# Two-part residual kernel: residual add by PSUM bank, loads one slot later, table loads a step sooner, four pairs' rows copied on chip

## What was changed

The add is made in two halves, one for each PSUM bank, each with its own semaphore step. A pair's load goes into the slot of the pair two back, so it is the pair six ahead. The kernel tables are stored and first loaded during step 6. Channels 0 and 1 take the rows of the last four pairs from SBUF, channel 2 is loaded in two parts, and the mask is made behind the first splits. All counts of `x1_ready` and `o_ready` double; `parts_of` gives the transfers that make up a channel's first load.

```diff
+        def parts_of(h):
+            return 6 if h < EARLY else 2 if h == EARLY else 1
...
             def stage1_step(i, first, last, midway=None):
                 if not first:
-                    at = offsets(i * NX + NX - 1, 1 if last else NX)
+                    at = offsets(i * NX + NX - 2, 2 if last else NX)
                 else:
-                    at = offsets(NX, NX - 1)
-                    at = (0, *at)
+                    at = offsets(NX, NX - 2)
+                    at = (0, 0, *at)
                 for s in range(NX):
                     if midway and s == 2:
                         midway()
                     p = i * NX + s
-                    sp.wait_ge(x1_ready, p + 1)
-                    if last and s == NX - 1:
+                    sp.wait_ge(x1_ready, 2 * p + 2)
+                    if last and s >= NX - 2:
                         for h in range(EARLY):
-                            copy_rows(h, PAIRS - 1, s)
+                            copy_rows(h, p, s)
                     store_x1(p, s)
-                    if not (last and s > 0):
-                        nxt = (s + NX - 1) % NX
-                        if not (first and s == 0):
-                            sp.wait_ge(x1_stored[nxt], 32 * (i + (1 if s > 0 else 0)))
-                            load_x(p + NX - 1, nxt)
-                            load_w(nxt, at[s])
-                    if last and 0 < s <= NT:
-                        load_toeplitz(s - 1, s - 1)
+                    if not (last and s >= 2) and not (first and s < 2):
+                        nxt = (s + NX - 2) % NX
+                        sp.wait_ge(x1_stored[nxt], 32 * (i + (1 if s >= 2 else 0)))
+                        load_x(p + NX - 2, nxt)
+                        load_w(nxt, at[s])
                     if last and 3 <= s < 3 + EARLY:
                         sp.wait_ge(x1_stored[s - 3], 32 * STEPS)
                         load_rows(s - 3, 0, 2 * (PAIRS - NX))
+                    if last and s == NX - 3:
+                        for n in (NX - 4, NX - 3):
+                            for h in range(EARLY):
+                                copy_rows(h, i * NX + n, n)
                     if last and s == NX - 2:
-                        for n in range(EARLY, s):
+                        for n in range(EARLY, NX - 4):
                             sp.wait_ge(x1_stored[n], 32 * STEPS)
                         for h in range(EARLY):
-                            load_rows(h, 2 * (PAIRS - NX), 2 * (PAIRS - 2))
-                            copy_rows(h, PAIRS - 2, s)
+                            load_rows(h, 2 * (PAIRS - NX), 2 * (PAIRS - 4))
+                    if last and s == NX - 1:
+                        load_rows(EARLY, 0, 2 * (PAIRS - NX))
+                    if not last and not first and isinstance(i, int) and i == SPLIT_STEP:
+                        if s == 2:
+                            store_kernel()
+                        if s >= NX - NT:
+                            if s == NX - NT:
+                                sp.wait_ge(s_kstored, 64)
+                            load_toeplitz(s + NT - NX, s + NT - NX)
...
-            store_kernel()
             for i in range(SPLIT_STEP + 1, STEPS - 1):
                 stage1_step(i, False, False)
-            sp.wait_ge(s_kstored, 64)
             stage1_step(STEPS - 1, False, True)
...
-            for s in range(EARLY, NX):
-                if s == NX - 2:
+            load_rows(EARLY, 2 * (PAIRS - NX), 2 * PAIRS)
+            for s in range(EARLY + 1, NX):
+                if s == NX - 4:
                     for h in range(EARLY):
-                        sp.wait_ge(c_loaded[h], 64)
+                        sp.wait_ge(c_loaded[h], 16 * parts_of(h))
                 load_channel(s, s)
...
             def add_mlp(i, s, masked):
                 p = i * NX + s
-                dve.wait_ge(o_ready, p + 1)
                 if not masked:
-                    V.scalar_tensor_tensor(out=xt[:, s, :], in0=flat(mlp_banks), scalar=b2_col[:, 0:1],
-                                           in1=xt[:, s, :], op0=ALU.add, op1=ALU.add).then_inc(x1_ready, 1)
+                    for half in range(2):
+                        cols = slice(half * HALF, (half + 1) * HALF)
+                        dve.wait_ge(o_ready, 2 * p + half + 1)
+                        V.scalar_tensor_tensor(out=xt[:, s, cols], in0=mlp_banks[:, half, :], scalar=b2_col[:, 0:1],
+                                               in1=xt[:, s, cols], op0=ALU.add, op1=ALU.add).then_inc(x1_ready, 1)
                     return
...
-                dve.wait_ge(x1_ready, PAIRS)
-                V.tensor_scalar(mask, iota_t[:], len_f[:, 0:1], None, ALU.is_lt).then_inc(mask_ready, 1)
-                dve.wait_ge(mask_ready, 1)
+                dve.wait_ge(x1_ready, 2 * PAIRS)
                 split_in(0, 0)
                 split_out(0, 0)
                 split_u(0, 0, 0)
                 split_u(0, 0, 1)
+                V.tensor_scalar(mask, iota_t[:], len_f[:, 0:1], None, ALU.is_lt).then_inc(mask_ready, 1)
+                dve.wait_ge(mask_ready, 1)
...
             def output(p, s, first):
                 pe.wait_ge(gelu_done, 2 * p + 2)
-                if not first:
-                    pe.wait_ge(x1_ready, p)
                 for bank in range(2):
+                    if not first:
+                        pe.wait_ge(x1_ready, 2 * p - 1 + bank)
                     for j in range(2):
                         ins = M(mlp_banks[j * H:(j + 1) * H, bank, :], w2_sb[:],
                                 hid[:, s % 2, j, bank * HALF:(bank + 1) * HALF], start=True, stop=True)
-                ins.then_inc(o_ready, 1)
+                    ins.then_inc(o_ready, 1)
```

More of the change, by code:

```diff
@@ L732, in step @@
                     if not (first and s < 2):
-                        act.wait_ge(o_ready, p - 1)
+                        act.wait_ge(o_ready, 2 * p - 2)
                     for j in (1, 0):
@@ L917, in add_mlp @@
                 p = i * NX + s
-                dve.wait_ge(o_ready, p + 1)
                 if not masked:
-                    V.scalar_tensor_tensor(out=xt[:, s, :], in0=flat(mlp_banks), scalar=b2_col[:, 0:1],
-                                           in1=xt[:, s, :], op0=ALU.add, op1=ALU.add).then_inc(x1_ready, 1)
+                    for half in range(2):
[3 more added lines that the diff above has]
+                                               in1=xt[:, s, cols], op0=ALU.add, op1=ALU.add).then_inc(x1_ready, 1)
                     return
+                dve.wait_ge(o_ready, 2 * p + 2)
                 if not (isinstance(p, int) and p == 0):
-                    dve.wait_ge(x1_ready, p)
+                    dve.wait_ge(x1_ready, 2 * p)
                 dve.sem_inc(dve_passed, 1)
@@ L930, in add_mlp @@
                 dve.wait_ge(tmp_done, 2 * p + 2)
-                V.tensor_tensor(xt[:, s, :], xt[:, s, :], tmp[:], ALU.add).then_inc(x1_ready, 1)
+                V.tensor_tensor(xt[:, s, :], xt[:, s, :], tmp[:], ALU.add).then_inc(x1_ready, 2)
             def step(i, last, masked):
@@ L1114, in output @@
                                 hid[:, s % 2, j, bank * HALF:(bank + 1) * HALF], start=True, stop=True)
-                ins.then_inc(o_ready, 1)
+                    ins.then_inc(o_ready, 1)
             def kernel_products():
                 pe.wait_ge(s_gmat, 1)
-                pe.wait_ge(x1_ready, K_STEP * NX - 1)
+                pe.wait_ge(x1_ready, 2 * (K_STEP * NX - 1))
                 for h in range(H):
@@ L1153, in turn @@
                 if q == 0:
-                    pe.wait_ge(c_loaded[s], 16 * (i + (4 if s < EARLY else 1)))
+                    pe.wait_ge(c_loaded[s], 16 * (i + parts_of(s)))
                 if not (first and s == 0):
@@ L1238, in step2 @@
                         carried(i, s, c)
-            pe.wait_ge(x1_ready, PAIRS)
+            pe.wait_ge(x1_ready, 2 * PAIRS)
             turn_gen(0, 0)
```

## The computation

```python
# x: (128, 64, 1024) f32
def _L0_cond_ref(x, session_ids, channel_counts, seq_lens, W_sess, b_sess, W2, b2):
    cmask = (arange(64)[None, :] < channel_counts[:, None])
    xm = x * cmask[:, :, None]
    h = einsum('bct,bch->bht', xm, W_sess[session_ids]) + b_sess[session_ids][:, :, None]
    h = gelu(h, approximate=False)
    out = einsum('bht,hs->bst', h, W2) + b2[None, :, None]
    return out * (arange(1024)[None, :] < seq_lens[:, None])[:, None, :]

def _L1_cond_ref(u, log_dt, C, log_A_real, A_imag, D, length):
    K = _get_kernel(log_dt, C, log_A_real, A_imag, 1024)   # (64, 1024), one kernel per channel
    y = causal_convolution(u, K) + u * D[:, None]           # by FFT of length 2048
    return y * (arange(1024)[None, :] < length[:, None])[:, None, :]

x = x + _L0_cond_ref(x, itok_B_0_7, _lenS, itok_B_2182_4065, ...)
x = x + _L1_cond_ref(x, ..., itok_B_78_3631)
```

## The kernel as it stood

| Profiled execution | value |
|---|---|
| its time | 622.38 us |
| its span | 620.5 us |
| TensorE busy (PE) | 579.8 us (93%) |
| VectorE busy (DVE) | 436.9 us (70%) |
| ScalarE busy (ACT) | 402.6 us (65%) |
| 60 to 130 us: PE, ACT, DMA share | 68.43 us, 64.09 us, 0.93 |
| 130 to 200 us: PE, ACT, DMA share | 63.08 us, 51.82 us, 0.88 |
| 256 to 270 us: PE, granted clock | 5.15 us, 0.60 |
| 300 to 600 us: PE, granted clock | 300.00 us, 1.00 |

### Its profile

The page is one execution under the profiler, slowest core; times in us unless marked ns, Lnnn a source line. Parts: engine busy times, 40 slices in busy tenths (PEclk is TensorE's granted clock), DMA queues, the critical chain, the costliest instruction groups (busy, mean ns, idle before and its releaser), DMA issues.

```text
span 620.5 us, 17218 instructions
## 1 busy us (share of the span) xinstructions
PE 579.8 (93%) x5744; PEld 411.1 (66%) x5745; DVE 436.9 (70%) x745; ACT 402.6 (65%) x703; POOL 443.9 (72%) x550
## 2 busy tenths in 40 slices
PE   6987999999898988389999999999999999999996
PEld 4222333332432322189999999999999999999995
DVE  5575778877687877347777777777777777777774
ACT  4898999898676777145555566655555665555553
POOL 3828999999989000228888888888888888888880
PEclk9998999999999999879999999999999999999999
DMA  6796989998979997765787788887777887777743
GB/s 183 230 303 202 310 286 318 286 320 286 295 202 309 295 312 204 240 239 176 212 222 214 216 226 227 221 219 208 219 207 223 223 224 224 212 212 214 217 127 137
DMA packets 63387, 145.83 MB, mean 235 GB/s; under 512 B 9323, under 2 KB 30582, under 8 KB 63350
## 3 DMA queue, kind: packets, MB, share of 16 engines
q1 hardware_dynamic: 62806, 145.10, 78.2%
q10 hardware_dynamic: 544, 0.27, 0.2%
HBM read 75.93 MB, written 67.27 MB: 231 GB/s over the span
## 4 chain that ended last, share of the span: by engine, by line
PE 65%; DMA 17%; SPq 10%; issue 3%; DVE 2%; ACT 2%; ACTq 0%; DVEq 0%
PE psum L1207 20%; DMA x_scratch<-xt 12%; PE psum L1184 11%; PE psum L1216 10%; PE psum L1159 9%; PE psum L1113 5%; PE psum L1189 3%; SPq L318 3%; PE psum L1101 3%; SPq L333 3%; PE psum L1166 2%; DMA xt<-in_x_dram 2%; SPq L313 2%; DVE xt L920 1%; SPq L325 1%
## 5 line engine op out<-in xcount | busy, mean ns | idle before, releaser
L1207 PE MATMUL psum<-toep,xs 128*128 128x256 f16 (+1 forms) x1536 | 158.8, 246 | 0.0
L736 ACT ACTIVATE hid<-psum,bias_all 128x1024 f32<-128x1024 f32 x128 | 135.5, 1109 | 30.0 <-PE psum L1103 29.9
L788 ACT ACTIVATE state<-psum 128x128 f16<-128x128 f32 x192 | 53.3, 278 | 144.3 <-PE psum L1184 128.7
L1207 PEld LDWEIGHTS psum<-toep,xs 128*128 128x128 f16 x1536 | 131.9, 98 | 10.5
L1113 PE MATMUL psum<-hid,w_sb 128*64 128x512 f32 x512 | 125.3, 607 | 8.6 <-DVE xt L920 4.3
L920 DVE SCALAR_TENSOR_TENSOR xt<-psum,b_col,xt 128x1024 f32<-128x1024 f32 x64 | 82.1, 1283 | 64.1 <-PE psum L1113 64.0
L959 DVE SCALAR_TENSOR_TENSOR xs<-psum,xs 128x512 f16<-128x512 f32 x128 | 88.5, 691 | 53.7 <-ACT xs L777 53.7
L486 POOL TENSOR_TENSOR gen<-far_u,near_c 128x512 f32 (+2 forms) x66 | 69.2, 1048 | 61.7 <-issue 56.8
L1101 PE MATMUL psum<-xs,w_tab 64*128 64x512 f16 x384 | 97.0, 387 | 12.6 <-ACT hid L736 12.3
L1184 PE MATMUL psum<-xs,in_tab 128*128 128x128 f16 x1152 | 96.3, 220 | 1.0 <-DVE xs L959 0.7
L1103 PE MATMUL psum<-xs,w_second 64*128 64x512 f16 x384 | 97.0, 388 | 0.0
(11 more groups left out here) (155 smaller groups left out, 767.1 us busy)
## 6 DMA issues: line engine op xcount, KB each, us to landing
xt<-in_x_dram SPq DMA_DIRECT2D x64, 512.0 KB, 5.2
x_scratch<-xt SPq DMA_DIRECT2D x128, 256.0 KB, 4.0
out_dram<-xt SPq DMA_DIRECT2D x64, 512.0 KB, 3.0
xt<-x_scratch SPq DMA_DIRECT2D x62, 512.0 KB, 5.3
toep<-k_halves SPq DMA_DIRECT2D x64, 128.0 KB, 6.0
w_second<-w_tab SPq DMA_DIRECT2D x64, 32.0 KB, 4.8
xt<-x_scratch SPq DMA_DIRECT2D x2, 448.0 KB
ws_raw<-in_L_cond_W_sess_dram ACTq DMA_DIRECT2D x1, 256.0 KB, 4.0
```

Source lines behind the costliest of these rows:

```text
L736: nc.scalar.activation(hid[:, s % 2, j, :], flat(hid_banks(s, j)), ACT.Gelu, bias=bias_all[:, bass.ds(2 * p + j, 1)], scale=UNSCALE).then_ ...
L1207: M(y[:, 0:CHUNK - b * P], u_halves[u][:, s % 2, PER * c + b, :], toep[:, s % NT, half, b * P:CHUNK], start=c % 2 == 0 and b == 0 and n == ...
```

## Expected

The prediction took TensorE to bound the first part, with SyncE's queue as slow, and the second part. It summed 0 for the pairs and 5 us saved at the turn: 623.4 - 5 = 618.4, predicting 618.5 us, 612.5 to 624.5.

## Timing with the edit

The edit cost 0.75% of the run time.

The changed kernel takes 627.07 us (median; 624.25 to 630.19), the kernel before, timed beside it, 622.38 us (619.24 to 626.9). The ratio is 1.0075, 95% interval 1.0056 to 1.0094: slower by about 4.7 us. The profiled execution has a span of 625.5 us against 620.5.

What follows compares the result with a forecast made beforehand.

Steps and rivals of the forecast that it cites:

- held loads and sooner adds give most of that back: First part, 64 pairs: dropped hold and sooner x1 offset most of 3.4 us less lead; 0, within 4 us either way.
- The other side: Shorter lead makes ScalarE wait 1 to 1.5 us more a step over seven steps, turn gives 3 back; 628 us; slower 0.20.
- The turn to the second part: Between the parts: only two copies follow the last add, done by 259.5 us with some queueing, not 264.54; saves 5 us.
- TensorE sets the pace: First part: TensorE bounds the pairs, hidden activations starting 3.41 us apart, with ScalarE nearly full and the SyncE queue as slow.

## Afterwards

### Why the prediction was wrong

The forecast was 618.5 us, 612.5 to 624.5; measured were 627.07 us. The main cause is the pair loads being issued six pairs ahead and not seven. With the loads alone put back to seven ahead the changed kernel took 618.1 us beside a kernel before of 622.0, 8.5 us less than the change by the ratios; the kernel before with the loads alone moved to six ahead took 635.2 us beside 622.0; five ahead took 675.7 us beside 621.1. Waits of ScalarE for x went from 13.3 to 26.4 us, and in the traces pairs 8 to 63 took 10.3 us longer.

- **The step that failed: "held loads and sooner adds give most of that back", so 0 for the pairs.** The load change takes a pair of lead, and it drops the wait that held a load back until the store of the pair before had landed. The runs give both prices: with the wait in, the changed kernel took 618.1 us beside 622.0 with seven ahead and 631.8 beside 621.1 with six, so the pair of lead costs 14.7 us by the ratios; dropping the wait (627.1 beside 622.4) gives 6.3 us back, less than half. The give-back had been read from one wide interval, 2.27 us from a store's start to the next load. Between 60 and 150 us the median of that interval is 1.78 us before and 1.37 us after, 0.4 us a pair; the sooner add is about 0.5 us more (1.28 in one piece, 0.75 for the second half). What else came back is that SyncE's queue, without the wait, caught up with the adds, but mostly in the second half of a step of eight pairs: at a step's start it reads eight offsets for 1.7 us, and one wait of 4 us for K to reach DRAM delays it in both kernels.
- **The reserve wasn't worked out.** It is the time from the issue of a load until ScalarE comes to split that pair, measured against the time a load takes to land (5.2 us median before, 5.5 after). For pairs 15 to 22 that time was 7.0 to 7.5 us before and 3.8 to 6.6 us after, 5.2 us in the median, as the end of the Gelu three pairs earlier less the load's issue. The first is above the landing time, the second about at it. Further on both kernels are near the landing time (medians of a step of eight pairs: 4.7 to 6.7 us before, 5.1 to 5.4 after). A late load delays the work that sets off the next one, so what is missing is paid in time and no longer shows as reserve; that would also explain why five ahead costs over three times the first pair lost, but it is argued and not shown by a run of its own.
- **The other side was named rightly and given too little.** It was "the shorter lead makes ScalarE wait for x in every step", at 628 us, with a chance of 0.20. It had 7 to 10.5 us for the pairs, spread over the steps, and 3 us back at the turn. The traces show 10.3 and 5.9 us, but 4.0 of the 10.3 fall in one step, pairs 40 to 47, and only 1.0 in the three steps before it.
- **The clock was no term of the sum.** Behind two waits for x TensorE ran at 1.2 GHz (0.50 from 195 to 201.5 us, 0.52 from 222 to 225.5), where the kernel before kept 1.00; by the spacing of the Gelus an estimate of 3.5 us of the 10.3.
- **The turn to the second part, 5 us, was near the 5.9 us in the trace, and that is partly luck.** The copies of four pairs' rows put into the kernel before alone brought nothing (623.4 us beside 622.9). On top of the add by banks and with seven ahead, the copies and the sooner table transfers together are worth about 2 us: 618.1 against 620.2 us, both beside 622.0, with intervals that overlap. And the kernel before with the loads alone moved to six ahead already has this stretch at 10.8 us and not 14.5, its queue being less behind. So part of the 5.9 us belongs to the load change, which loses more elsewhere. Even in the changed kernel the queue is the limit at the turn: the last add ends at 266.43 us, and SyncE, busy with stores and row loads, comes to the last two copies only at 268.14.
- **"TensorE sets the pace" at 3.41 us was wrong.** It was the loop over one pair of PSUM banks: the output products take 1.95 us and the add 1.30, and each waited for the other to end. By banks the pace is 3.27 us. The Trainium skill, in "Perfetto Trace Analysis", section "Matmuls", says that independent matmul groups should rotate through PSUM banks so that draining one overlaps the next; the trace agrees, with 3.41 us against 3.27. Alone it brought only 1.7 us (620.2 beside 622.0): its Gelus were 1.7 us ahead of the kernel before at pair 20 and 0.2 us at pair 36, with 5.1 us of waits for x in between.
- **The table transfers moved into step 6 were not the harm**: with them put back the time was 628.5 us beside 622.0.

What stays open: the read of the offsets, moved behind the first load of a step, made the change slower still (632.5 us beside 622.9). The trace shows the delay moved to the second load, which explains no gain; where some 4 us more came from wasn't settled. Nor was it tried to give the lead back with a ninth slot for x in SBUF.

### What to carry to other kernels

When a change shifts a prefetch, work out the reserve before all else: from the issue of the load to the moment its first reader comes to it, at the step's worst place, against the landing time in the same stretch. If the two are near, a slot less costs time, most of all where the queue that issues the loads is held up, and a wait that it saves must be measured by its median over many pairs, not by one row. A hunk that shortens the lead and drops a wait is two changes: try each alone. And a faster inner loop pays only while the loads keep up: look for what becomes late next.

### What the runs showed of the hardware

- SyncE's queue is itself a resource. In the changed kernel one pair's stores, load and weight copy take 1.15 + 0.64 + 0.86 = 2.65 us of issuing (medians between 60 and 200 us) out of 3.3, and six copies of two rows from SBUF to SBUF take 3.3 us (L409). The Trainium skill, in "DMA: Bandwidth & Descriptors", section "Issuing engines are not separate DMA queues", calls the time that a sequencer takes to start a DMA usually small relative to the DMA. It is for the 512 KB loads, 0.64 us against 5.5 to land; it isn't for a copy of two rows, about 0.5 us of the 1.99 us from its issue to its landing. At the turn 7.3 us of the chain, from 260.79 to 268.14 us, are the queue's issues, ahead of that one copy.
- The price of a pair of lead isn't fixed. With the wait for the store, seven and six pairs ahead gave 618.1 and 631.8 us; without it, six and five ahead gave 627.1 and 675.7 us, the kernel otherwise the same.
- TensorE's clock fell to 1.2 GHz in an idle stretch of 4.8 us (192.1 to 196.9 us; granted clock 0.50 from 195 to 201.5), and two intervals between Gelus were then 4.2 and 4.3 us, against 3.27 us at 2.4 GHz.
